# Fused four-layer transformer kernel: the second quantisation of the last layer, with block maxima, scales and rounding rearranged

## The chip, the cores and the metric

The kernel runs on one core of one Trainium2 chip. The metric is device time in microseconds (us), the median of three runs of the whole kernel, which is one launch: four attention layers and four feed-forward layers over 8 sequences of 128 positions with 512 features.

## The reference, cut to what matters

All that the change touches is in the last feed-forward layer, in the part behind the product of its gate and up projections. `h` holds 8 x 128 rows of 1376 features.

```python
def _fp8_block_qdq(v):                       # blocks of BLK = 16 features
    s = maximum(max(abs(vb)) / 448.0, 1e-08)
    q = (vb / s).astype(float8_e4m3fn).astype(float32) * s
def _quant_act(x2d, reorder_index, select_num):          # select_num = 128
    g = maximum(max(abs(x2d)) / (448.0 * 6.0), 1e-08)    # one g for all rows
    xr = (x2d / g)[:, reorder_index]
    normal = _fp8_block_qdq(xr[:, :n])
    outl = xr[:, n:]
    q1 = _fp8_block_qdq(outl)
    q2 = _fp8_block_qdq(outl - q1)
    return concatenate([normal, q1, q2], axis=1), g
h = silu(gate) * up
Am, gm = _quant_act(h, ri_mid, 128)
y = Am @ Wd.T * gm
x = x + tanh(g_ffn[3]) * y
```

The scale `gm` needs the largest value of all of `h`, so that nothing of this second quantisation can end before the last gate and up product has. The last 128 of the 1376 features get a second pass over what the first left of them. The kernel adds `q1` and `q2`, since both meet the same weights.

## The kernel before, in words

Each engine has a program of its own, written out in order, and the engines meet by semaphores alone. The order of work on an engine is that of the code, and a barrier parts the layers. `pairs` is a hardware loop that does two batches per turn, one for each value of `u` (the buffer). A batch `b` is one sequence of 128 rows, one row per partition.

The last layer (functions with the ending `_f3`) has two halves. In the first, for each batch, TensorE (`pe_f3`) turns the normalised input (L1787), reorders it (L1794), turns the quantised input (L1801), and multiplies by the gate and up weights in three chunks of 512, 512 and 352 features (`CH`, L1814). VectorE (`dve_f3`) quantises the input (`quant`, which calls `quant8`), and in `hidden` multiplies silu(gate) by up for each chunk (L1700) into the buffer `H`, and takes one maximum per row and batch (L1703). ScalarE (`act_f3`) does the silu (L1762) and copies. TensorE's third chunk of batch b waits until VectorE has done the first chunk of b (semaphore `s3_H`), since it writes the same PSUM bank.

Between the halves VectorE takes the maximum over the eight batches (L1719), GpSimd the maximum over all partitions (L1515), and `dve_scale` makes `gm` and its reciprocal.

In the second half, for each batch: VectorE quantises 1376 features in `quant_h`, that is in `quant8` (L1634 to L1672). This is a chain of dependent operations with a drain after each: block maxima (L1650), scales (L1653 to L1660), a multiplication by the inverse scales (L1662), `round8` (L1626 to L1632: exponent bits masked, made into a magic number, then added and taken away), a multiplication by the scales (L1666), and then the same for the last 128 features of what is left over (L1646, L1650 to L1671). TensorE turns the result in 11 blocks (`turn_h`, L1838), ScalarE copies the turned blocks from PSUM to SBUF (`QT_out`, L1777 and L1779), TensorE multiplies by the down weights (`down`, L1845, 11 products in float32, 22 instructions in the trace), VectorE adds to `X` (`add`, L1730), and SyncE stores 256 KB (L1861). TensorE's order is turn 0, down 0, turn 1, down 1, and so on. VectorE's is quantise 0, quantise 1, add 0, quantise 2, add 1, and so on. H, turned blocks and results have two buffers each. `f3_HT` is the copied block array, banks 6 and 7 hold the results.

Of the kernel before, what the change touches and what calls it, by code (L numbers as in the profile page):

```python
# [19 lines left out]
ALU = mybir.AluOpType  # L20
ACT = mybir.ActivationFunctionType
# [61 lines left out]
def build(nc, t, out):  # L83
    ctx = ExitStack()
    with ctx:
# [1532 lines left out]
        s3_AT, s3_ATo, s3_GU, s3_sl, s3_H = sem("f3_AT"), sem("f3_AT_out"), sem("f3_gateup"), sem("f3_silu"), sem("f3_H")  # L1618
        s3_Q, s3_QT, s3_QTo, s3_Y, s3_X = sem("f3_Q"), sem("f3_QT"), sem("f3_QT_out"), sem("f3_Y"), sem("f3_X")
        CH = [(0, 512), (512, 512), (1024, I3 - 1024)]  # L1620

# [52 lines left out]
        def dve_f3(dve):  # L1674
# [19 lines left out]
            def hidden(b, u, more=True):  # L1694
                for c, (at, w) in enumerate(CH):
                    r = (u + c) % 2
                    if c == 2 and more:
                        low(b + 2, u)
                    dve.wait_ge(s3_sl, b * 3 + (c + 1))
                    dve.scalar_tensor_tensor(out=H[:, ds(b * I3 + at, w)], in0=bank[:, 5 + 2 * r, 0:w], scalar=f3_g,  # L1700
                                             in1=f3_sl[r][:, 0:w], op0=ALU.mult, op1=ALU.mult).then_inc(s3_H, 1)
                dve.drain()
                dve.tensor_reduce(f3_am[:, ds(b, 1)], H[:, ds(b * I3, I3)], AX.X, ALU.max, apply_absolute_value=True)  # L1703
            middle(0, 0, True)
# [13 lines left out]
            dve.drain()  # L1718
            dve.tensor_reduce(f3_mx, f3_am, AX.X, ALU.max).then_inc(s3_am, 1)  # L1719
            dve_scale(dve, f3_gm, f3_rgm, 2)  # L1720
            dve.tensor_tensor(f3_tg, f3_gm, tcol[:, 7:8], ALU.mult)
            dve.drain()

            def quant_h(b, u):
                quant8(dve, H[:, ds(b * I3, I3)], f3_rgm, q8_A[u], I3).then_inc(s3_Q, 1)
                dve.drain()

            def add(b, u):
                dve.wait_ge(s3_Y, b + 1)
                dve.scalar_tensor_tensor(out=Xb(b), in0=bank[:, 6 + u, :], scalar=f3_tg, in1=Xb(b),  # L1730
                                         op0=ALU.mult, op1=ALU.add).then_inc(s3_X, 1)
            quant_h(0, 0)

            def last(b, u):
                quant_h(b + 1, 1 - u)
                add(b, u)
            last(0, 0)
            pairs(dve, 1, B - 1, last)
            add(B - 1, 1)

# [3 lines left out]
        def act_f3(act):  # L1744
# [29 lines left out]

            def QT_out(b, u):
                act.wait_ge(s3_QT, b + 1)
                act.activation(f3_HT[u][:, 0:1280].rearrange("p (a n) -> p a n", n=P),  # L1777
                               bank[:, 0:3, :].rearrange("p a (c n) -> p (a c) n", n=P)[:, 0:10, :], ACT.Copy)
                act.activation(f3_HT[u][0:IL, 1280:1408], bank[0:IL, 2, 256:384], ACT.Copy)  # L1779
                act.drain().then_inc(s3_QTo, 1)  # L1780
            pairs(act, 0, B, QT_out)

        def pe_f3(pe):
# [50 lines left out]
            def turn_h(b, u):  # L1834
                pe.wait_ge(s3_Q, b + 1)
                for i in range(IT):
                    h = height(i)
                    mm = pe.transpose(bank[0:h, i // 4, (i % 4) * P:(i % 4 + 1) * P], q8_A[u][:, i * P:i * P + h], eye[:, :])  # L1838
                mm.then_inc(s3_QT, 1)

            def down(b, u):
                pe.wait_ge(s3_QTo, b + 1)
                for i in range(IT):
                    h = height(i)
# [5 lines left out]

            def both(b, u):
                down(b, u)
                turn_h(b + 1, 1 - u)
            both(0, 0)
            pairs(pe, 1, B - 1, both)
            down(B - 1, 1)

# [139 lines left out]
```

## Time and profile before

| what | value |
|---|---|
| median of three runs | 2216.75 us |
| the three runs | 2216.61, 2216.75, 2221.14 us |
| span of the profiled execution, first to last instruction | 2220.1 us |
| TensorE busy (matmul) | 1858.9 us, 84% |
| VectorE busy | 1300.2 us, 59% |
| ScalarE busy | 574.2 us, 26% |
| GpSimd busy | 379.0 us, 17% |
| mean granted TensorE clock | 0.922 of full |

The profile is one execution. Its engines are PE (TensorE), PEld (TensorE's weight load), DVE (VectorE), ACT (ScalarE), POOL (GpSimd) and SP (SyncE). The time of the profiled execution outside the profiler is not given; its span lies between the median and the highest of the three runs. In a timeline each row has the start and the busy time in us, the engine, the line of the kernel, the operation, output and input, the count, and in brackets the idle time of the engine before it with what ended that. In a group row the busy us and the mean ns of one stand after the first bar, and after the second the idle us before all of them. A window row has the stretch, its length, the busy us (and instructions) of PE, PEld, DVE, ACT and POOL, then the granted clock (1.00 is 2.4 GHz, 0.50 is 1.2 GHz), the busy share of the DMA engines and GB/s.

### The profile page before, as it was taken

Reading aid. Unit: us, or ns where it says so; the run is one execution under the profiler, and the core shown is the slowest. Engines: PE = TensorE matmul, PEld = TensorE weight load, DVE = VectorE, ACT = ScalarE, POOL = GpSimd, SP = SyncE. Lnnn points to the kernel's source line nnn. Section 1 sums busy time; section 2 is a strip of 40 time slices with the busy share of each in tenths; the row PEclk is TensorE's granted clock in tenths of the full one; section 3 lists DMA queues with packets and bytes.
Section 4 is the critical chain, followed back from the end, with each engine's and each line's share of the span. In section 5 each row is a group of like instructions: output and inputs, shape, how many; then the busy total and the mean of one; then the engine's idle time right before and its main releaser. Section 6 shows DMA issues by size and latency. Waiting matters only on the chain.

```text
span 2220.1 us, 24643 instructions
## 1 busy us (share of the span) xinstructions
PE 1858.9 (84%) x7976; PEld 1253.7 (56%) x7976; DVE 1300.2 (59%) x2186; ACT 574.2 (26%) x1774; POOL 379.0 (17%) x300
## 2 busy tenths in 40 slices
PE   5999676999999988788599899898998956899587
PEld 2555353676667664344377677676776745455233
DVE  5899764363636363773744635636546475564686
ACT  1455363131313121221221312313213113111000
POOL 1444232210101000000413213122132123000000
PEclk9899786999999998899699999999999987999779
DMA  4000200001000100120011111111111023000000
GB/s 182 0 0 0 73 1 0 22 3 34 9 27 14 57 23 15 38 90 0 3 44 40 47 58 40 41 55 49 38 35 51 27 59 102 0 0 0 5 14 19
DMA packets 26112, 73.06 MB, mean 33 GB/s; under 512 B 3400, under 2 KB 8840, under 8 KB 22872
## 3 DMA queue, kind: packets, MB, share of 16 engines
q1 hardware_dynamic: 21432, 58.49, 7.6%
q0 software_dynamic: 4640, 14.09, 2.3%
q8 instruction: 18, 0.29, 0.1%
q14 instruction: 22, 0.18, 0.0%
HBM read 64.84 MB, written 7.73 MB: 33 GB/s over the span
## 4 chain that ended last, share of the span: by engine, by line
PE 55%; DVE 19%; issue 11%; DVEq 5%; ACTq 3%; ACT 2%; DMA 2%; POOL 2%; SPq 0%; POOLq 0%
PE bank L71 28%; PE bank L1814 7%; PE bank L893 4%; PE bank L836 4%; DVE slab L1084 2%; PE bank L871 2%; DVE small L424 2%; PE bank L1394 2%; ACTq L956 2%; DVE small L1076 1%; PE bank L1385 1%; DVEq L431 1%; DVE slab L1107 1%; DMA slab<-in_ctxT 1%; PE bank L1845 1%
## 5 line engine op out<-in xcount | busy, mean ns | idle before, releaser
L71 PE MATMUL bank<-x_part,x_part 128*128 128x512 f32 (+2 forms) x2176 | 619.3, 405 | 10.2 <-DVE X L1125 10.1
L71 PEld LDWEIGHTS bank<-x_part,x_part 128*128 128x128 f32 (+2 forms) x2176 | 401.4, 188 | 121.8 <-DVE X L1125 22.9
L986 POOL TENSOR_TENSOR x_part<-slab,x_part 128x2048 fp32r<-128x2048 f32 (+5 forms) x50 | 158.1, 3182 | 406.8 <-ACTq L923 406.0
L953 ACT ACTIVATE slab<-bank,small 128x128 f32<-128x128 f32 (+1 forms) x384 | 149.3, 401 | 187.7 <-DVE small L1076 186.5
L71 PE MATMUL bank<-x_part_-4096_65,x_part 128*128 128x512 f32 x512 | 165.6, 402 | 8.4 <-DVE slab L1055 6.7
L893 PE MATMUL bank<-slab 128*96 128x512 f32 (+1 forms) x256 | 129.6, 608 | 47.8 <-DVE slab L1107 47.8
L1814 PE MATMUL bank<-slab 128*128 128x512 f32 (+1 forms) x384 | 150.1, 548 | 0.7 <-ACT slab L1753 0.7
L836 PEld LDWEIGHTS bank<-slab 96*128 96x128 f32 (+1 forms) x1024 | 127.8, 193 | 25.3 <-issue 24.1
L1076 DVE TENSOR_REDUCE small<-bank 128x4 f32<-128x512 f32 (+1 forms) x96 | 83.1, 866 | 96.5 <-PE bank L836 96.5
L836 PE MATMUL bank<-slab 96*128 96x128 f32 (+1 forms) x1024 | 131.1, 277 | 0.0
L71 PE MATMUL bank<-x_part_-4096_49,x_part 128*96 128x512 f32 x384 | 124.8, 400 | 1.7 <-DVE x_part L1031 1.7
L1055 DVE TENSOR_SCALAR slab<-bank,cols 128x512 f32<-128x512 f32 x64 | 48.0, 751 | 129.7 <-PE bank L71 129.3
L1125 DVE SCALAR_TENSOR_TENSOR X<-bank,tcol,X 128x512 f32<-128x512 f32 x96 | 71.8, 748 | 86.4 <-PE bank L71 86.4
L71 PEld LDWEIGHTS bank<-x_part_-4096_65,x_part 128*128 128x128 f32 x512 | 98.0, 191 | 33.4 <-DVE slab L1055 7.2
L373 ACT ACTIVATE slab<-bank,small 128x128 f32<-128x128 f32 x256 | 90.5, 366 | 91.9 <-DVE small L424 91.9
L1814 PEld LDWEIGHTS bank<-slab 128*128 128x128 f32 x384 | 72.4, 190 | 71.7 <-issue 58.4
L943 ACT ACTIVATE slab<-bank 96x512 f32<-96x512 f32 (+1 forms) x32 | 19.0, 595 | 347.3 <-PE bank L71 346.7
L1084 DVE TENSOR_TENSOR slab<-slab,small 128x512 f32<-128x512 f32 (+1 forms) x96 | 103.8, 1081 | 7.5 <-issue 0.4
L696 POOL TENSOR_TENSOR slab<-slab,small 128x512 f32<-128x512 f32 (+1 forms) x24 | 25.5, 1062 | 445.7 <-DVE slab L692 445.7
L871 PE MATMUL bank<-eye,slab 128*128 128x128 f32 x512 | 74.3, 279 | 30.7 <-DVE slab L1084 30.6
L1845 PE MATMUL bank<-slab 128*128 128x512 f32 (+1 forms) x176 | 88.9, 666 | 12.1 <-ACTq L1780 12.1
L922 ACT ACTIVATE x_part<-slab 128x2048 fp32r<-128x2048 f32 (+5 forms) x50 | 62.9, 1306 | 120.7 <-DMA slab<-in_wo 108.8
(241 smaller groups left out, 2831.0 us busy)
## 6 DMA issues: line engine op xcount, KB each, us to landing
slab<-in_wq SPq DMA_DIRECT2D x8, 1024.0 KB, 4.8
slab<-in_wo SPq DMA_DIRECT2D x8, 1024.0 KB, 4.8
slab<-in_ctx SPq DMA_DIRECT2D x16, 256.0 KB, 2.7
slab<-in_ctxT SPq DMA_DIRECT2D x2, 2048.0 KB, 7.7
quantised_gate_up<-slab SPq DMA_DIRECT2D x16, 256.0 KB
slab<-in_wq SPq DMA_DIRECT2D x4, 768.0 KB, 4.3
slab<-in_wo SPq DMA_DIRECT2D x4, 768.0 KB, 5.4
X<-in_x SPq DMA_DIRECT2D x2, 1024.0 KB, 6.8
```

Source lines behind the costliest of these rows:

```text
L71: mm = pe.matmul(to, l, r, start=first and i == 0, stop=last and i == 2)
L373: act.activation(x0_E[r][:, h * P:(h + 1) * P], bank[:, r, h * P:(h + 1) * P], ACT.Exp, bias=nm0[r][:, h:h + 1], accum_out=sm0[r][:, h:h + 1])
L836: mm = pe.matmul(bank[:, 2 * (b % 2) + at // 512, at % 512:at % 512 + P], qT[0:HD, h, b * P:(b + 1) * P], kT[0:HD, s, b * P:(b + 1) * P], ...
L871: mm = pe.transpose(T[:, s, h * P:(h + 1) * P], Eb[b % 2][:, h * nk + s * P:h * nk + (s + 1) * P], eye[:, :])
L893: mm = pe.matmul(O_[0:HD, :], v[:, s, b, :], ET[b % 2][:, s * 512:(s + 1) * 512], start=(s == 0), stop=(s == nsrc - 1))
L953: act.activation(Eb[b % 2][:, at:at + nk], bank[:, 2 * (b % 2) + at // 512, at % 512:at % 512 + nk], ACT.Exp, bias=nm[b % 2][:, h:h + 1], ...
L986: pool.tensor_tensor(low_[0:n], w[0:n], high[0:n].bitcast(F32), ALU.subtract)
L1076: dve.tensor_reduce(nm[b % 2], flat(S[b % 2]).rearrange("p (h n) -> p h n", h=G), AX.X, ALU.max, negate=True).then_inc(s_mx, 1)
L1084: dve.tensor_tensor(e3, e3, rc[b % 2].unsqueeze(2).to_broadcast([P, G, nk]), ALU.mult).then_inc(s_EN, 1)
L1125: dve.scalar_tensor_tensor(out=X[:, b * D:(b + 1) * D], in0=Y_, scalar=tg(L), in1=X[:, b * D:(b + 1) * D], op0=ALU.mult, op1=ALU.add).then ...
L1814: mm = pe.matmul(bank[:, 4 + 2 * r + s_, 0:w], f3_AT[u][:, k * P:(k + 1) * P], w_[:, k, at:at + w], start=(k == 0), stop=(k == KC - 1))
L1845: mm = pe.matmul(bank[:, 6 + u, :], f3_HT[u][0:h, i * P:(i + 1) * P], wdT[0:h, i, :], start=(i == 0), stop=(i == IT - 1))
```

## The change: what it does

- In the first half, `hidden` takes 86 block maxima per row instead of one maximum, keeps them for all batches (`h_scale`), raises a copy to at least 1e-30 and makes its reciprocal (`h_inv`).
- The maximum over the batches is taken over these 8 x 86 values. Then all inverse scales are made by one operation (`h_inv` times 448, at most `f3_cap`) and all scales, negated, by two.
- `divide` multiplies a batch by its inverse scales, two batches ahead of the rest. ScalarE takes the magnitude (Abs, times 2^20) into a second buffer (`magnitude`), and the rounding is two operations with two inputs each instead of four. The last 128 features are treated in the same way: ScalarE's part of it stands at the head of `QT_out`.
- VectorE's `add` comes two batches later, and TensorE's `down` waits for the add that frees its bank.
- Each buffer of the second half (`h_U`, `h_M`, `h_A`, `h_O`, `h_OM`) is doubled and lies where the gate and up weights were.

```diff
--- before.py
+++ after.py
@@ -1617,6 +1617,15 @@
                                                     sem("f3_XR"), sem("f3_A"))
         s3_AT, s3_ATo, s3_GU, s3_sl, s3_H = sem("f3_AT"), sem("f3_AT_out"), sem("f3_gateup"), sem("f3_silu"), sem("f3_H")
         s3_Q, s3_QT, s3_QTo, s3_Y, s3_X = sem("f3_Q"), sem("f3_QT"), sem("f3_QT_out"), sem("f3_Y"), sem("f3_X")
+        s3_U, s3_M, s3_O, s3_OM = s0_xn, s0_qk_out, s0_v_out, s0_qkv
+        n_U, n_M, n_O, n_OM = B, B, B, B
+        NB3 = I3 // BLK
+        h_U, h_M, h_A = ([view((2 * k + i) * I3, I3) for i in range(2)] for k in range(3))
+        h_O, h_OM = ([view(6 * I3 + (2 * k + i) * SEL, SEL) for i in range(2)] for k in range(2))
+        h_os, h_oi = [small[:, 700 + 8 * i:708 + 8 * i] for i in range(2)], small[:, 716:724]
+        f3_cap = small[:, 724:725]
+        f3_late = FREE + 4 * I3 + 1024
+        h_scale, h_inv = view(f3_late, B * NB3), view(f3_late + B * NB3, B * NB3)
         CH = [(0, 512), (512, 512), (1024, I3 - 1024)]
 
         def round8(dve, v, n):
@@ -1700,7 +1709,13 @@
                     dve.scalar_tensor_tensor(out=H[:, ds(b * I3 + at, w)], in0=bank[:, 5 + 2 * r, 0:w], scalar=f3_g,
                                              in1=f3_sl[r][:, 0:w], op0=ALU.mult, op1=ALU.mult).then_inc(s3_H, 1)
                 dve.drain()
-                dve.tensor_reduce(f3_am[:, ds(b, 1)], H[:, ds(b * I3, I3)], AX.X, ALU.max, apply_absolute_value=True)
+                largest = h_scale[:, ds(b * NB3, NB3)]
+                inverse = h_inv[:, ds(b * NB3, NB3)]
+                dve.tensor_reduce(largest, blocks(H[:, ds(b * I3, I3)]), AX.X, ALU.max, apply_absolute_value=True)
+                dve.drain()
+                dve.tensor_scalar(inverse, largest, 1e-30, None, ALU.max)
+                dve.drain()
+                dve.reciprocal(inverse, inverse)
             middle(0, 0, True)
             middle(1, 1, True)
             low(0, 0)
@@ -1716,26 +1731,78 @@
             hidden(B - 2, 0, more=False)
             hidden(B - 1, 1, more=False)
             dve.drain()
-            dve.tensor_reduce(f3_mx, f3_am, AX.X, ALU.max).then_inc(s3_am, 1)
+            dve.tensor_reduce(f3_mx, h_scale, AX.X, ALU.max).then_inc(s3_am, 1)
             dve_scale(dve, f3_gm, f3_rgm, 2)
+            dve.tensor_scalar(f3_cap, f3_rgm, 1e8, None, ALU.mult)
             dve.tensor_tensor(f3_tg, f3_gm, tcol[:, 7:8], ALU.mult)
             dve.drain()
-
-            def quant_h(b, u):
-                quant8(dve, H[:, ds(b * I3, I3)], f3_rgm, q8_A[u], I3).then_inc(s3_Q, 1)
-                dve.drain()
+            dve.tensor_scalar(h_inv, h_inv, 448.0, f3_cap, ALU.mult, ALU.min)
+            dve.drain()
+
+            def divide(b, u):
+                dve.tensor_tensor(blocks(h_U[u]), blocks(H[:, ds(b * I3, I3)]), each(h_inv[:, ds(b * NB3, NB3)], P, NB3),
+                                  ALU.mult).then_inc(s3_U, 1)
+
+            def rounded(v, M):
+
+                dve.scalar_tensor_tensor(out=v, in0=M, scalar=1.5 * 2.0 ** 14, in1=v, op0=ALU.max, op1=ALU.add)
+                dve.drain()
+                dve.scalar_tensor_tensor(out=M, in0=M, scalar=1.5 * 2.0 ** 14, in1=v, op0=ALU.max, op1=ALU.subtract)
+                dve.drain()
+
+            def first_part(b, u, first):
+                dve.wait_ge(s3_M, b + (n_M + 1))
+                rounded(h_U[u], h_M[u])
+                if not first:
+                    dve.wait_ge(s3_QT, b - 1)
+                dve.tensor_tensor(blocks(h_A[u]), blocks(h_M[u]), each(h_scale[:, ds(b * NB3, NB3)], P, NB3), ALU.mult)
+                dve.drain()
+
+            def outlier(b, u):
+                dve.scalar_tensor_tensor(out=h_O[u], in0=H[:, ds(b * I3 + (I3 - SEL), SEL)], scalar=f3_rgm,
+                                         in1=h_A[u][:, I3 - SEL:I3], op0=ALU.mult, op1=ALU.subtract)
+                dve.drain()
+                dve.tensor_reduce(h_os[u], blocks(h_O[u]), AX.X, ALU.max, apply_absolute_value=True)
+                dve.drain()
+                dve.tensor_scalar(h_os[u], h_os[u], 1.0 / 448.0, 1e-8, ALU.mult, ALU.max)
+                dve.drain()
+                dve.reciprocal(h_oi, h_os[u])
+                dve.drain()
+                dve.tensor_tensor(blocks(h_O[u]), blocks(h_O[u]), each(h_oi, P, SEL // BLK), ALU.mult).then_inc(s3_O, 1)
+
+            def second_part(b, u):
+                dve.wait_ge(s3_OM, b + (n_OM + 1))
+                rounded(h_O[u], h_OM[u])
+                dve.tensor_tensor(blocks(h_OM[u]), blocks(h_OM[u]), each(h_os[u], P, SEL // BLK), ALU.mult)
+                dve.drain()
+                A = h_A[u][:, I3 - SEL:I3]
+                dve.tensor_tensor(A, A, h_OM[u], ALU.subtract).then_inc(s3_Q, 1)
 
             def add(b, u):
                 dve.wait_ge(s3_Y, b + 1)
                 dve.scalar_tensor_tensor(out=Xb(b), in0=bank[:, 6 + u, :], scalar=f3_tg, in1=Xb(b),
                                          op0=ALU.mult, op1=ALU.add).then_inc(s3_X, 1)
-            quant_h(0, 0)
-
-            def last(b, u):
-                quant_h(b + 1, 1 - u)
-                add(b, u)
-            last(0, 0)
-            pairs(dve, 1, B - 1, last)
+            divide(0, 0)
+            dve.tensor_scalar(h_scale, h_scale, f3_rgm, -1.0 / 448.0, ALU.mult, ALU.mult)
+            dve.drain()
+            dve.tensor_scalar(h_scale, h_scale, -1e-8, None, ALU.min)
+            divide(1, 1)
+            dve.drain()
+
+            def last(b, u, first=False, more=True):
+                first_part(b, u, first)
+                outlier(b, u)
+                if more:
+                    divide(b + 2, u)
+                second_part(b, u)
+                if not first:
+                    add(b - 2, u)
+            last(0, 0, True)
+            last(1, 1, True)
+            pairs(dve, 2, B - 2, last)
+            last(B - 2, 0, more=False)
+            last(B - 1, 1, more=False)
+            add(B - 2, 0)
             add(B - 1, 1)
 
         def pool_f3(pool):
@@ -1772,13 +1839,25 @@
             AT_out(B - 1, 1)
             silu(B - 1, 1, more=False)
 
-            def QT_out(b, u):
+            def magnitude(b, u):
+                act.wait_ge(s3_U, b + (n_U + 1))
+                act.activation(h_M[u], h_U[u], ACT.Abs, scale=2.0 ** 20).then_inc(s3_M, 1)
+
+            def QT_out(b, u, more=True):
+                act.wait_ge(s3_O, b + (n_O + 1))
+                act.activation(h_OM[u], h_O[u], ACT.Abs, scale=2.0 ** 20).then_inc(s3_OM, 1)
+                if more:
+                    magnitude(b + 2, u)
                 act.wait_ge(s3_QT, b + 1)
                 act.activation(f3_HT[u][:, 0:1280].rearrange("p (a n) -> p a n", n=P),
                                bank[:, 0:3, :].rearrange("p a (c n) -> p (a c) n", n=P)[:, 0:10, :], ACT.Copy)
                 act.activation(f3_HT[u][0:IL, 1280:1408], bank[0:IL, 2, 256:384], ACT.Copy)
                 act.drain().then_inc(s3_QTo, 1)
-            pairs(act, 0, B, QT_out)
+            magnitude(0, 0)
+            magnitude(1, 1)
+            pairs(act, 0, B - 2, QT_out)
+            QT_out(B - 2, 0, more=False)
+            QT_out(B - 1, 1, more=False)
 
         def pe_f3(pe):
             def turn(b, u):
@@ -1835,11 +1914,13 @@
                 pe.wait_ge(s3_Q, b + 1)
                 for i in range(IT):
                     h = height(i)
-                    mm = pe.transpose(bank[0:h, i // 4, (i % 4) * P:(i % 4 + 1) * P], q8_A[u][:, i * P:i * P + h], eye[:, :])
+                    mm = pe.transpose(bank[0:h, i // 4, (i % 4) * P:(i % 4 + 1) * P], h_A[u][:, i * P:i * P + h], eye[:, :])
                 mm.then_inc(s3_QT, 1)
 
-            def down(b, u):
+            def down(b, u, first=False):
                 pe.wait_ge(s3_QTo, b + 1)
+                if not first:
+                    pe.wait_ge(s3_X, b - 1)
                 for i in range(IT):
                     h = height(i)
                     mm = pe.matmul(bank[:, 6 + u, :], f3_HT[u][0:h, i * P:(i + 1) * P], wdT[0:h, i, :],
@@ -1848,11 +1929,13 @@
             pe.wait_ge(s3_H, 2 + 3 * B)
             turn_h(0, 0)
 
-            def both(b, u):
-                down(b, u)
+            def both(b, u, first=False):
+                down(b, u, first)
                 turn_h(b + 1, 1 - u)
-            both(0, 0)
-            pairs(pe, 1, B - 1, both)
+            both(0, 0, True)
+            both(1, 1, True)
+            pairs(pe, 2, B - 2, both)
+            both(B - 2, 0)
             down(B - 1, 1)
 
         def sp_f3(sp):
```

## Rows read from the trace of the kernel before

**Rows 1.** Windows: the first half, and the second half from its first turn.
```profile
1900.00:2067.00 167.00, 166.30 (x490) 88.44 (x489) 86.91 (x181) 25.52 (x39) 0.00 (x0) 1.00 0.00 0
2088.00:2217.00 129.00, 104.32 (x264) 49.88 (x264) 103.44 (x162) 11.18 (x16) 0.00 (x0) 0.85 0.04 14
```

**Rows 2.** Timeline of DVE; start, busy time, then the instruction.
```profile
2070.52 0.16 DVE L1719 TENSOR_REDUCE small<-small 128x1 f32<-128x8 f32 x1
2071.25 0.15 DVE L1496 TENSOR_SCALAR small<-small 128x1 f32<-128x1 f32 x1 [0.57 <-POOL small L1515]
2100.04 0.35 DVE L1646 SCALAR_TENSOR_TENSOR slab<-slab,small 128x128 f32<-128x128 f32 x1
2103.81 0.75 DVE L1730 SCALAR_TENSOR_TENSOR X<-bank,small,X 128x512 f32<-128x512 f32 x1
2104.48 1.58 DVE L1650 TENSOR_REDUCE small<-slab 128x86 f32 x1
2188.16 1.58 DVE L1650 TENSOR_REDUCE small<-slab 128x86 f32 x1
```

**Rows 3.** Timeline of PE in the second half, same columns.
```profile
2088.12 2.58 PE L1838 MATMUL bank<-eye,slab 128*128 128x128 f32 x11 [20.57 <-DVE slab L1671]
2092.22 11.50 PE L1845 MATMUL bank<-slab 128*128 128x512 f32 x22 [1.51 <-ACTq L1780]
2137.27 1.42 PE L1838 MATMUL bank<-eye,slab 128*128 128x128 f32 x11 [0.41 <-DVE slab L1671]
2140.20 11.40 PE L1845 MATMUL bank<-slab 128*128 128x512 f32 x22 [1.51 <-ACTq L1780]
2157.99 12.74 PE L1845 MATMUL bank<-slab 128*128 128x512 f32 x22 [1.51 <-ACTq L1780]
2204.07 1.42 PE L1838 MATMUL bank<-eye,slab 128*128 128x128 f32 x11 [1.54 <-DVE slab L1671]
2207.00 9.71 PE L1845 MATMUL bank<-slab 128*128 128x512 f32 x22 [1.51 <-ACTq L1780]
```

**Rows 4.** Windows in the second half, for the clock.
```profile
2095.80:2119.80 24.00, 19.05 (x52) 8.54 (x50) 21.34 (x36) 1.40 (x2) 0.00 (x0) 1.00 0.03 12
2119.80:2130.00 10.20, 8.23 (x18) 4.68 (x19) 8.95 (x12) 1.40 (x2) 0.00 (x0) 0.50 0.07 26
2140.20:2143.70 3.50, 3.50 (x4) 1.52 (x5) 3.20 (x5) 0.00 (x0) 0.00 (x0) 0.51 0.00 0
```

**Rows 5.** Groups by line and shape, 2068 to 2221 us.
```profile
L1632 DVE TENSOR_TENSOR slab<-slab 128x1376 f32<-128x1376 f32 x8 | 12.7, 1593 | 1.2 <-issue 0.8
L1628 DVE TENSOR_SCALAR slab<-slab 128x1376 f32<-128x1376 f32 x8 | 7.0, 877 | 0.6
L1657 DVE RECIPROCAL small<-small 128x86 f32<-128x86 f32 x8 | 5.5, 691 | 0.6
L1653 DVE TENSOR_SCALAR small<-small 128x86 f32<-128x86 f32 x8 | 2.1, 266 | 0.6
L1655 DVE TENSOR_SCALAR small<-small 128x86 f32<-128x86 f32 x8 | 1.6, 206 | 0.6
L1632 DVE TENSOR_TENSOR slab<-slab 128x128 f32<-128x128 f32 x8 | 2.3, 293 | 0.6
L1628 DVE TENSOR_SCALAR slab<-slab 128x128 f32<-128x128 f32 x8 | 1.8, 228 | 0.6
```

**Rows 6.** Groups by line and shape of ACT, whole span.
```profile
L922 ACT ACTIVATE x_part<-slab 128x1536 fp32r<-128x1536 f32 x4 | 5.9, 1474 | 6.3 <-DVEq L165 6.3
```

**Rows 7.** Line L1762 alone; least, median, most ns.
```profile
L1762 ACT ACT_TABLE_LOAD  x3: 1283/1283/1283, 1899.9 to 1985.7; - x3
```

**Rows 8.** Timelines of DVE, then PE, in the first half.
```profile
1955.10 0.75 DVE L1700 SCALAR_TENSOR_TENSOR slab<-bank,small,slab 128x512 f32 x1 [0.31 <-issue]
...
1958.48 4.90 PE L1814 MATMUL bank<-slab 128*128 128x352 f32 x16
```

**Rows 9.** Groups by line and shape of DVE, whole span.
```profile
L1084 DVE TENSOR_TENSOR slab<-slab,small 128x512 f32<-128x512 f32 x64 | 61.7, 964 | 5.1 <-issue 0.4
```

## The prediction

> **What bounds the kernel now.** I read the windows by engine first, then the timelines of VectorE and TensorE in the second half, then the windows again for the clock.
>
> The first half is TensorE's: in the 167 us from 1900 on it is busy for 166.3, at the full clock [rows 1]. The second half, 129 us, has it busy for 104.3 at a mean clock of 0.85, and VectorE for 103.4 [rows 1]. The reader is to see which of the two sets the pace. VectorE starts a batch's block maxima at 2104.48 and again, five batches on, at 2188.16: 83.68 / 5 = 16.74 us per batch [rows 2]. TensorE needs less: at the full clock its turn takes 1.42, it then waits 1.51 for ScalarE's copy, and the down product takes 9.71. From 2204.07 to 2207.00 + 9.71 = 2216.71 that is 12.64 us, with nothing between [rows 3]. So VectorE's chain of dependent operations sets the pace, and TensorE waits for it at five of the seven turns after the first, as in the two rows with a wait of 0.41 and 1.54 [rows 3].
>
> These waits cost a second time. The granted clock is 1.00 from 2095.8 to 2119.8, and 0.50 for the 10.2 us behind, after TensorE had stood idle for some 3.9 us; after the shorter wait at 2137.27 it is 0.51 from 2140.2 to 2143.7 [rows 4]. The down product then takes 11.40, and 12.74 in a longer spell, instead of 9.71 [rows 3]. Because VectorE sets the pace these spells are hidden today; they count once TensorE does.
>
> **The change, part by part.**
>
> VectorE per batch. A drain costs about 0.08 between two operations (0.6 us of idle time before eight) [rows 5]. Removed: the block maximum 1.58 + 0.08 [rows 2]; the two products with the global scale 2 x 0.34, the scale 0.28, the reciprocal 0.77 [rows 5]; of the rounding, two one-input operations at 0.877 (L1626 has the time of L1628) and two two-input ones at 1.593, with drains 5.26, become two two-input ones, 3.35: 1.91 less. For 128 features the same is 4 operations of 0.228 and 0.293 (1.36 with drains), against two of 0.293 (0.74): 0.62 less [rows 5]. The sum removed is 1.66 + 0.68 + 0.28 + 0.77 + 1.91 + 0.62 = 5.92. The batch goes from 16.74 to 10.8 us. The whole-width product with the inverse scales stays (now `divide`), as does the add.
>
> No row shows a scalar_tensor_tensor with 1376 SBUF inputs. Below it is bounded by the one-input 0.877, above by 2.2, the rate of a slower stretch (second rival). I take 1.593, the same shape with two inputs [rows 5], nearest since both read two tensors. The ends move the batch to 9.4 and 12.0, still below 12.64.
>
> So the bound changes hands: TensorE's 12.64 per batch is next, and VectorE has 1.8 us to spare. ScalarE's new work: one Abs of 1376 and one of 128 per batch. A copy of 1536 from SBUF takes 1.474 [rows 6], so the large one takes under that (I take 1.35) and both under 3, where ScalarE is busy for 1.4 us in a period of 12.64. It stands ahead of the copy of the same batch in ScalarE's queue, and the copy waits for TensorE's turn, which comes after VectorE's second part, itself behind `divide`. So the large Abs has the second part (about 1.5 us by the operations above) and the turn (1.42) to finish in: cost nothing. If that cover were gone, it would cost up to 1.35 per batch.
>
> The other new wait is VectorE's for the small Abs: it stands behind the previous batch's copy in ScalarE's queue. Behind VectorE's wait are the second part, the add and the next batch. With TensorE as the bound, VectorE gets it as the down product of the batch before starts; it needs some 2 us more, and that product lasts 9.71. Cost nothing, 7 us to spare. `down` waits for the add two batches back, which VectorE issues right behind the second part, ahead of the copy: nothing. The same buffer is written by `first_part` only when its last turn is over, which is a batch earlier: nothing. Stores start two batches later but the last one as before; the end behind the last add stays.
>
> ScalarE's table load takes 1.283, and line L1762, the silu, shows three, the last at 1985.7, none behind it [rows 7]. The Trainium skill, "ScalarE: Activation LUTs", section "Table sets: the hidden batching unit", says that cheap functions, abs and copy among them, are in every set, so that a switch between them loads nothing. By that rule the term is zero; no row here has an Abs. Were it wrong, it is the third rival.
>
> The first half gains, per batch, a maximum with a constant (0.206 + 0.08) and a reciprocal (0.691 + 0.08): 1.05 us on VectorE [rows 5]. Its next deadline is the first chunk: done at 1955.10 + 0.75 = 1955.85, wanted by TensorE's third chunk at 1958.48 [rows 8]. 2.6 us to spare, so nothing; above, with 0.3 us of issue time at each of three operations, 2.0, nothing either. For the last batch it is bare.
>
> The stretch between the halves is bare, with TensorE idle. Added: those 1.05; the final maximum over 688 values instead of 8, at 1.04 ns each (from 1.593 and 0.293) 0.71 more than the 0.16 of now [rows 2, 5]; `f3_cap` 0.16, like the 0.15 of its kind [rows 2]; `h_inv`, a one-input operation on 688 at 0.52 ns each, 0.58 with a pointer scalar (0.266 against 0.206) + 0.08; the two on `h_scale` 1.26; `divide` of batch 1, 1.67, and of batch 2, 1.59. Sum 7.1. Removed: the 5.92 of above, of the first batch. Net +1.2, between 0.5 (issue gaps of now go) and 2.2 (as many again).
>
> **The sum.** Before, from the first turn at 2088.12 to the end of the last product at 2216.71: 128.6 us [rows 3]. After: first turn to first product 4.10; the first product at the low clock in part, 11.50 to 12.74 [rows 3], I take 12.1; then 7 x 12.64 = 88.5. Together 104.7, 23.9 less. Then come low spells: every turn is now followed by the 1.51 of idle time alone. The gap at 2105 lies in a stretch at 1.00 [rows 4], the one before 2207.00 left its product at 9.71 though 1.54 of idle time stood ahead of the turn [rows 3], and a third, at 2172, is like them. The one with 0.41 ahead of it lost 11.40 - 9.71 = 1.69. I take one spell in seven, 1.7; the ends are 0 and 3, so 0 to 5.1. Sum: 23.9 - 1.7 - 1.2 = 21.0 us less. The span of the profiled execution would go from 2220.1 to 2199.1. It lies 3.4 above the median, and the same difference off the median of 2216.75 gives 2195.8, so **2196**. Ends of this case: with 0.5, 11.50 and no spell 24.0 less than now plus nothing lost, about 2192; with 2.2, 12.74 and three spells 2201.
>
> **The rivals.**
>
> The clock. The turn and the gap come in every batch, so each may cost a spell. For it: one of four such gaps did, and all long ones. Against: the three others. Six spells more at 1.69 give 2206, and at the 3.03 of the long ones (12.74 - 9.71) [rows 3] 7 x 3.03 - 1.7 = 19.5 more, 2215. The Trainium skill, "TensorE: Matmul & The Clock Gate", section "A second HAM failure mode: psum-queue depth-cycling", tells of a kernel in which short idle times between groups of matmuls made the clock swing. By that rule every batch would pay, 2206 or later; the trace agrees with it in one gap of four.
>
> VectorE stays the bound. A 128 x 512 product with a broadcast took 964 ns in the attention stage [rows 9], where 293 + 384 x 1.04 = 692 is this stage's rate [rows 5]: two-input operations can be slower. Four of 1.593 per batch at 964 / 692 give 10.8 + 2.5 = 13.3, 0.7 over TensorE: 7 x 0.7 = 5, so 2201. Against: the eight products of the same kind in this stage average 1593 with next to no spread, and GpSimd is idle here (0.00 in the windows [rows 1]).
>
> A table load per switch between Abs and copy. If it falls between the turn and the copy, 8 x 1.28 = 10.3 [rows 7]: 2206. Against: copy and silu alternate in the first half with only three loads.
>
> The other side: the ring. VectorE waits for the small Abs, which waits behind the copy, which waits for the turn, which waits for VectorE. If this lets only one batch run at a time, a batch costs 10.8 + 12.64 = 23.4 us, and 7 x 10.8 more is 76: 2271, slower than now. It decides from 3.0 us of exposed wait per batch (21.0 / 7). For it: each engine takes its instructions in the order written. Against: by the order worked out above, VectorE's first part and `divide` of the next batch stand ahead of that wait, and only some 2 us behind it.
>
> The change does less than it says if the first half runs late: 2.6 us of cover lost and 1 us more per batch would give 8 more, 2204.
>
> **How the numbers follow.** Forecast 0.72; clock in every batch 0.12; VectorE the bound 0.06; table loads 0.03; first half late 0.02; the ring 0.04, and 0.01 for something that eats all of it. Only the ring is slower. Faster 0.95, same 0.01, slower 0.04, where 0.2% (4.4 us) is what a measurement of this kernel can tell from no change. The range takes the forecast's own 2192 to 2201 and reaches into the clock and VectorE cases: 2191 to 2205.
>
> **What would show it.** Right: L1845's start to start about 12.7 us, VectorE idle before its small rounding or its add, two STT of about 1.59 per batch, no table load behind 2070, the first turn about 1.2 us later than now, TensorE in the first half as busy as before. Wrong: TensorE waiting for VectorE at the turns (VectorE bound or ring), a clock of 0.5 behind each turn, or a longer first half.

## The result, and the profile after

The changed kernel took 2192.98 us (median of 4 runs, 2191.66 to 2195.63), the kernel before 2217.07 (median of 4). The ratio is 0.9888, with a 95% interval of 0.9874 to 0.9902: about 25 us less. (The 2216.75 of the table before is the median of the first three of these four runs.) The prediction was 2196, with 2191 to 2205 as range.

The page of the changed kernel, span and first two engines:

```profile
span 2192.4 us, 24548 instructions
PE 1841.4 (84%) x7976; PEld 1245.3 (57%) x7976; DVE 1266.1 (58%) x2134; ACT 586.9 (27%) x1790; POOL 379.6 (17%) x300
```

The timeline of TensorE in the second half of the changed kernel (L1917 turns, L1926 products), which answers to [rows 3]:

```profile
2086.20 2.58 PE L1917 MATMUL bank<-eye,slab 128*128 128x128 f32 x11 [20.72 <-DVE slab L1779]
2090.29 11.39 PE L1926 MATMUL bank<-slab 128*128 128x512 f32 x22 [1.51 <-ACTq L1855]
2101.52 1.36 PE L1917 MATMUL bank<-eye,slab 128*128 128x128 f32 x11
2104.40 9.71 PE L1926 MATMUL bank<-slab 128*128 128x512 f32 x22 [1.51 <-ACTq L1855]
...
2166.81 9.71 PE L1926 MATMUL bank<-slab 128*128 128x512 f32 x22 [1.51 <-ACTq L1855]
2176.36 1.37 PE L1917 MATMUL bank<-eye,slab 128*128 128x128 f32 x11
2179.23 9.71 PE L1926 MATMUL bank<-slab 128*128 128x512 f32 x22 [1.51 <-ACTq L1855]
```

No turn after the first has a bracket: TensorE no longer waits for VectorE. What is left is the wait for ScalarE's copy, 1.51 to 1.59 us per batch, and every product but the first takes 9.71. The window behind the first product shows the clock at 1.00 throughout, where [rows 1] has 0.85:

```profile
2094.00:2190.00 96.00, 84.06 (x249) 40.49 (x247) 55.85 (x89) 17.95 (x25) 0.00 (x0) 1.00 0.05 20
```

The timeline of VectorE in the changed kernel: first the stretch between the halves, then the last operation of batch 1 (L1779, which TensorE's turn waits for), then one batch.

```profile
2066.11 0.58 DVE L1709 SCALAR_TENSOR_TENSOR slab<-bank,small,slab 128x352 f32<-128x352 f32 x1 [3.85 <-ACT slab L1829]
...
2069.49 0.87 DVE L1734 TENSOR_REDUCE small<-slab 128x1 f32<-128x688 f32 x1
...
2072.35 1.59 DVE L1743 TENSOR_TENSOR slab<-slab 128x1376 f32<-128x1376 f32 x1
2073.86 0.57 DVE L1786 TENSOR_SCALAR slab<-slab,small 128x688 f32<-128x688 f32 x1
2074.51 0.52 DVE L1788 TENSOR_SCALAR slab<-slab 128x688 f32<-128x688 f32 x1
2074.94 1.58 DVE L1743 TENSOR_TENSOR slab<-slab 128x1376 f32<-128x1376 f32 x1
...
2095.10 0.29 DVE L1779 TENSOR_TENSOR slab<-slab 128x128 f32<-128x128 f32 x1
...
2107.05 1.58 DVE L1748 SCALAR_TENSOR_TENSOR slab<-slab 128x1376 f32<-128x1376 f32 x1
2108.70 1.59 DVE L1750 SCALAR_TENSOR_TENSOR slab<-slab 128x1376 f32<-128x1376 f32 x1
...
2117.25 0.29 DVE L1748 SCALAR_TENSOR_TENSOR slab<-slab 128x128 f32<-128x128 f32 x1 [1.77 <-ACT slab L1848]
...
2119.22 1.58 DVE L1748 SCALAR_TENSOR_TENSOR slab<-slab 128x1376 f32<-128x1376 f32 x1
```

One batch is 12.17 us (from 2107.05 to 2119.22), of which 1.77 is a wait for the small magnitude: VectorE's own time is 10.4. The groups of the two new kinds of work (mean ns behind the busy us):

```profile
L1748 DVE SCALAR_TENSOR_TENSOR slab<-slab 128x1376 f32<-128x1376 f32 x8 | 12.7, 1584 | 0.1
L1844 ACT ACTIVATE slab<-slab 128x1376 f32<-128x1376 f32 x8 | 10.7, 1342 | 11.5 <-DVE slab L1743 11.5
```

Since executions of one kernel differ by some us in the 1900 us that nobody changed, I compare traces by two stretches: **bare**, from the start of VectorE's last chunk of the first half (2066.11) to the first turn (2086.20), and **stage**, from there to the end of the last product (2188.94). For the other kernels both are read from the same rows of their traces.

| kernel | bare | stage | both |
|---|---|---|---|
| before | 19.9 | 128.6 | 148.5 |
| changed | 20.1 | 102.7 | 122.8 |

25.7 us of the difference are there. The two profiled spans differ by 27.7; the other 2.1 lie ahead of the first row above (2068.18 against 2066.11). That row also moves between kernels whose code ahead of it is the same: it starts at 2059.17 in the shorter start and at 2068.89 in the long gap, both below. So I give no cause for the 2.1.

### The profile page after: what moved, and what is told of

Read it like the earlier page. It is cut to its first block, busy times and chain, and to the rows that moved or that the text cites. A ratio compares the mean times of both kernels' runs of the same rounds, so it can differ in the third digit from the quotient of the medians.

```text
span 2192.4 us, 24548 instructions
## 1 busy us (share of the span) xinstructions
PE 1841.4 (84%) x7976; PEld 1245.3 (57%) x7976; DVE 1266.1 (58%) x2134; ACT 586.9 (27%) x1790; POOL 379.6 (17%) x300
## 4 chain that ended last, share of the span: by engine, by line
PE 58%; DVE 16%; issue 11%; DVEq 5%; ACT 3%; ACTq 3%; DMA 2%; POOL 2%; SPq 0%; POOLq 0%
PE bank L71 29%; PE bank L1893 7%; PE bank L893 4%; PE bank L1926 4%; PE bank L836 4%; DVE slab L1084 2%; PE bank L871 2%; DVE small L424 2%; ACTq L956 2%; PE bank L1394 2%; DVE small L1076 1%; PE bank L1385 1%; DVEq L431 1%; DVE slab L1107 1%; DMA slab<-in_ctxT 1%
## 5 line engine op out<-in xcount | busy, mean ns | idle before, releaser
L71 PE MATMUL bank<-x_part,x_part 128*128 128x512 f32 (+2 forms) x2176 | 619.1, 405 | 10.2 <-DVE X L1125 10.1
L1893 PE MATMUL bank<-slab 128*128 128x512 f32 (+1 forms) x384 | 150.1, 548 | 0.7 <-ACT slab L1820 0.7
L1926 PE MATMUL bank<-slab 128*128 128x512 f32 (+1 forms) x176 | 79.3, 607 | 12.4 <-ACTq L1855 12.4
```

Of the source, the lines that this page charges most:

```text
L71: mm = pe.matmul(to, l, r, start=first and i == 0, stop=last and i == 2)
L1893: mm = pe.matmul(bank[:, 4 + 2 * r + s_, 0:w], f3_AT[u][:, k * P:(k + 1) * P], w_[:, k, at:at + w], start=(k == 0), stop=(k == KC - 1))
L1926: mm = pe.matmul(bank[:, 6 + u, :], f3_HT[u][0:h, i * P:(i + 1) * P], wdT[0:h, i, :], start=(i == 0), stop=(i == IT - 1))
```

## Experiments

All numbers of "both" below compare with 148.5 (before) and 122.8 (changed). Ratios are to the kernel before. Bare and stage come from one execution each. Where nothing ahead of the first turn was changed, bare is 20.1 in every trace (changed kernel, long and middle gap, turn ahead, add one batch later). The first product, which runs in part at the low clock, takes 11.1 to 12.5 us from trace to trace, so a stage is good to about 1 us. The diffs are cut to the lines that matter; drains are left out of most, and so is what follows on the other engines.

**Rounding in four operations again.**

```diff
-                dve.scalar_tensor_tensor(out=v, in0=M, scalar=1.5 * 2.0 ** 14, in1=v, op0=ALU.max, op1=ALU.add)
-                dve.scalar_tensor_tensor(out=M, in0=M, scalar=1.5 * 2.0 ** 14, in1=v, op0=ALU.max, op1=ALU.subtract)
+                dve.tensor_single_scalar(M.bitcast(I32), v.bitcast(I32), 0x7F800000, ALU.bitwise_and)
+                dve.tensor_scalar(M, M, 2.0 ** -6, 1.5 * 2.0 ** 20, ALU.max, ALU.mult)
+                dve.tensor_tensor(v, v, M, ALU.add)
+                dve.tensor_tensor(M, M, v, ALU.subtract)
```

> The changed kernel with one part undone: the rounding is four operations on VectorE again (exponent bits masked, magic number made, added, taken away), and ScalarE makes no magnitude. Theory A (TensorE's chain of turn, copy and down product, 12.46 us per batch in the changed kernel's trace, is the bound, and VectorE needs 10.45 of it, 12.18 from small rounding to small rounding less the 1.77 of waiting): VectorE goes to 10.45 + 1.91 + 0.62 = 13.0, so the batch goes to about 13.0, 7 x 0.5 = 4 us, and the bare stretch before the first turn gets 2.5 longer: the span is about 6 us above the changed kernel, near 2199. Rival B (VectorE still sets the pace): 8 x 2.5 = 20 us more, near 2213.

(ScalarE's magnitudes are gone too.) Ratio 0.988 (0.9864 to 0.9897), bare 23.2, stage 102.95, both 126.1: 3.3 more in the trace, 3.1 of it bare. The ratio can't tell this kernel from the changed one; the trace can, by its bare stretch. Four of VectorE's batches took 13.3 to 13.6 us, more than TensorE's 12.46, and yet no turn waited. What theory A left out is VectorE's lead, the time by which a quantised batch is ready ahead of its turn. In the changed kernel batch 1 is ready at 2095.4, and the first turn and product, at the low clock, keep TensorE until 2101.5: 6.1 us. Here, with the longer rounding, the lead at batch 1 is 3.5 us (ready at 2103.17, turn at 2106.66). It shrinks by some 0.7 per batch to 0.7 at batch 5 (ready at 2155.90, turn at 2156.57), and then grows again, since the last two batches have no division ahead and take 11.35. VectorE's rows, then TensorE's, for batches 1 and 5:

```profile
2102.88 0.29 DVE L1782 TENSOR_TENSOR slab<-slab 128x128 f32<-128x128 f32 x1
2155.61 0.29 DVE L1782 TENSOR_TENSOR slab<-slab 128x128 f32<-128x128 f32 x1
2106.66 1.36 PE L1914 MATMUL bank<-eye,slab 128*128 128x128 f32 x11
2156.57 1.36 PE L1914 MATMUL bank<-eye,slab 128*128 128x128 f32 x11
```

**Scales per batch again.**

```diff
             def divide(b, u):
+                dve.tensor_reduce(largest, blocks(H[:, ds(b * I3, I3)]), AX.X, ALU.max, apply_absolute_value=True)
+                dve.tensor_scalar(inverse, largest, 1e-30, None, ALU.max)
+                dve.reciprocal(inverse, inverse)
+                dve.tensor_scalar(inverse, inverse, 448.0, f3_cap, ALU.mult, ALU.min)
+                dve.tensor_scalar(largest, largest, f3_rgm, -1.0 / 448.0, ALU.mult, ALU.mult)
+                dve.tensor_scalar(largest, largest, -1e-8, None, ALU.min)
```

> The changed kernel with the other part undone: the first half takes one maximum per row as in the kernel before, and block maxima, reciprocal and both scales are made per batch in the second half, ahead of each division; the two-operation rounding with ScalarE's magnitude stays. Theory A: VectorE goes to 10.45 + 3.7 = 14.1 us per batch and becomes the bound: 7 x 1.7 = 12 us; three divisions with their scales stand before the first turn, 3 x 3.7, less 3.5 us of work that is no longer done there for all batches at once: 7.5 more. Together about 19 us above the changed kernel, near 2212. Rival C (most of the gain came from the rounding, the scales being hidden): within 5 us of the changed kernel.

Ratio 0.9922 (0.9899 to 0.9945), bare 27.0, stage 105.1, both 132.1: 9.3 more. The bare part is 6.9, with 7.5 expected. The stage grew by 2.4, not 12: the lead again, 2.8 us at batch 1 (ready at 2104.51, turn at 2107.28) and 0.4 at batch 3. TensorE's timeline shows when it ran out, with waits at the turns of batches 4 and 5 only:

```profile
2132.20 1.36 PE L1918 MATMUL bank<-eye,slab 128*128 128x128 f32 x11
...
2145.67 1.42 PE L1918 MATMUL bank<-eye,slab 128*128 128x128 f32 x11 [0.82 <-DVE slab L1783]
...
2159.53 1.42 PE L1918 MATMUL bank<-eye,slab 128*128 128x128 f32 x11 [1.15 <-DVE slab L1783]
```

So with the order of work as changed, either part alone already gives most: 148.5 to 132.1 with the rounding alone, to 126.1 with the scales alone, to 122.8 with both. A kernel with the new order and neither part was not run.

**One and three dummy operations** per batch, ahead of the wait for the small magnitude:

```diff
                     divide(b + 2, u)
+                for _ in range(1):      # or 3
+                    dve.tensor_tensor(q8_U, H[:, 0:I3], H[:, 0:I3], ALU.add)
+                    dve.drain()
```

> The changed kernel with one more VectorE operation per batch in the second half, a sum of 1376 values into an unused buffer (1.59 + 0.08 us), ahead of the wait for ScalarE's small magnitude. Theory A: VectorE has 2.0 us per batch to spare, so that the batch stays at 12.46, and only the first, which is bare, costs 1.7: near 2195. Rival B (VectorE is the bound or nearly so): 8 x 1.67 = 13 us more.

> As the kernel with one more operation, but with three (5.0 us per batch). Theory A: VectorE becomes the bound at 10.45 + 5.0 = 15.45 us per batch: 5.0 + 7 x 3.0 = 26 us above the changed kernel, near 2219, and TensorE waits some 3 us at each turn, with its clock at the lower level for part of the time, which costs nothing since VectorE sets the pace. Rival B: 8 x 5.0 = 40 us more.

One: ratio 0.9887 (0.9864 to 0.9909), bare 21.8, stage 103.6 (0.9 more, which is the first product at 12.27), and no turn waits: VectorE has the 1.7 us to spare, rival B falls. Three: ratio 0.9954 (0.9939 to 0.997), bare 25.1, stage 115.9, both 141.0, 18 more instead of 26. VectorE now sets the pace up to batch 5: from batch 2 on it has one ready every 15.3 to 15.7 us, with 15.45 expected. The expectation took that pace for all seven; but batch 1 still has a lead of 2.1 us, and the last two batches, without division, are ready before TensorE is. The long products of [rows 3] are back behind the waits:

```profile
2137.22 2.61 PE L1920 MATMUL bank<-eye,slab 128*128 128x128 f32 x11 [2.60 <-DVE slab L1779]
2141.41 12.34 PE L1929 MATMUL bank<-slab 128*128 128x512 f32 x22 [1.58 <-ACTq L1858]
```

**A longer gap, and a middle one,** between turn and product, by copying all or 512 of the turned columns twice:

```diff
                 act.activation(f3_HT[u][0:IL, 1280:1408], bank[0:IL, 2, 256:384], ACT.Copy)
+                act.drain()
+                act.activation(f3_HT[u][:, 0:512], bank[:, 0, :], ACT.Copy)      # middle; long: all of 0:1280
```

> The changed kernel with ScalarE's copy of the turned blocks done twice, so that TensorE stands idle for some 2.8 us instead of 1.51 between each turn and its product. Theory A (TensorE's chain is the bound): 8 x 1.3 = 10 us more, near 2203, if the clock stays at its upper level. Rival D (a gap like this lowers the granted clock, as the gap with 0.41 ahead of it did in the kernel before): each spell costs 1.7 more, 7 of them 12, so near 2215. If VectorE were the bound, the added time would be under 5 us.

> The changed kernel with 512 columns of ScalarE's copy done twice, so that TensorE's idle time between turn and product is about 2.2 us, between the changed kernel's 1.51 (product always at 9.71 behind the first) and the 2.8 of the run with the whole copy doubled (11.1 to 12.8 every time). If the loss of clock sets in gradually with the gap, some products are at 9.71 and some above 11, by where in the stretch the gap falls: 8 x 0.7 = 5.4 us plus 1.5 for each low spell. If it sets in at once, all seven are above 11 (16 us more) or none (5.4 more).

The long one gave back all that the change brought: ratio 0.9994 (0.9981 to 1.0006), both 146.9. 10.5 us of the 24 are the copies (8 x 1.31), the rest is the clock: every product is long, and the granted clock is 0.87 over the seven batches.

```profile
2127.74 11.16 PE L1929 MATMUL bank<-slab 128*128 128x512 f32 x22 [2.90 <-ACTq L1858]
...
2142.99 11.40 PE L1929 MATMUL bank<-slab 128*128 128x512 f32 x22 [2.89 <-ACTq L1858]
2106.00:2215.00 109.00, 88.95 (x232) 42.21 (x232) 46.93 (x75) 25.26 (x31) 0.00 (x0) 0.87 0.05 17
```

The middle one (one execution) stands between: of the seven products behind the first, two are long. Both is 131.2, 8.4 more: 8 x 0.67 = 5.4 for the copies and 3.4 for the two long products, less 0.3 since its first product took 11.10.

```profile
2131.16 9.71 PE L1928 MATMUL bank<-slab 128*128 128x512 f32 x22 [2.25 <-ACTq L1857]
...
2144.32 11.40 PE L1928 MATMUL bank<-slab 128*128 128x512 f32 x22 [2.26 <-ACTq L1857]
```

With 1.51 to 1.59 none of seven is long, in the changed kernel and in six others of this section; with 2.18 to 2.26 two of seven; with 2.8 to 2.9 all. The clock rival of the prediction was real, and 1.3 us of copy away. The Trainium skill, "TensorE: Matmul & The Clock Gate", section "A second HAM failure mode: psum-queue depth-cycling", tells of a kernel in which frequent short idle times between groups of matmuls made the clock swing; the rows of the long and the middle gap agree, those at 1.51 to 1.59 show no swing.

The length of the idle time alone does not decide. With a wait ahead of the turn added to the gap behind it, 0.41 + 1.51 in the kernel before was followed by a long product [rows 3] and 1.54 + 1.51 was not, nor were 0.82 + 1.59 and 1.15 + 1.58 in the kernel with scales per batch. What else decides stays open.

**The turn ahead,** in two sets of banks, so that the copy runs beside a product:

```diff
             def both(b, u, first=False):
-                down(b, u, first)
                 turn_h(b + 1, 1 - u)
+                down(b, u, first)
-            both(0, 0, True)
+            down(0, 0, True)
+            turn_h(1, 1)
```

> The changed kernel with the turned blocks in two sets of three PSUM banks and TensorE's order changed from the third batch on: turn b+1 stands before down b, so that ScalarE's copy runs beside a down product. Theory A: TensorE's batch falls from 12.46 to 1.36 + 9.6 = 11.0 us, just over VectorE's 10.45; the second and third batch wait for VectorE at the start. About 7 us less than the changed kernel, near 2186. Rival B (VectorE at 12 us or more per batch): no gain, or up to 2 us slower since the order makes down b wait for the quantisation of b+1.

Ratio 0.985 (0.9834 to 0.9867), bare 20.1, stage 95.8, both 115.9: 6.9 less than the changed kernel, about the 7 expected. A batch of TensorE is 10.65, with no gap:

```profile
2139.65 1.36 PE L1917 MATMUL bank<-eye,slab 128*128 128x128 f32 x11
2140.86 9.61 PE L1926 MATMUL bank<-slab 128*128 128x512 f32 x22
2150.30 1.36 PE L1917 MATMUL bank<-eye,slab 128*128 128x128 f32 x11
```

**The same with GpSimd's division.**

```diff
+                pool.wait_ge(s3_O, b + (n_O - 1))       # pool_f3
+                pool.tensor_tensor(blocks(h_U[u]), blocks(H[:, ds(b * I3, I3)]), each(...), ALU.mult).then_inc(s3_U, 1)
```

> As the kernel with the turn ahead, and the division of each batch by its scales is done by GpSimd instead of VectorE. The trace has 1.06 us for a 128x512 product of GpSimd, so about 2.7 us for 1376. Theory E: VectorE falls to 8.9 us per batch, but TensorE stays at 11.0; the bare stretch before the first turn loses two divisions of VectorE (3.2) and its first one takes 1.1 longer: 2 us less than with the turn ahead alone, near 2184. Rival F (VectorE and GpSimd slow each other when both read SBUF, as the attention stage's 964 against 692 ns hints): VectorE's two-input operations go up by some 40% beside each 2.7 us of GpSimd, and the gain of the bare stretch is lost: no faster than with the turn ahead.

Ratio 0.9906 (0.9885 to 0.9927), bare 28.3, stage 99.8: 12 us worse than without. Rival F was right, and stronger than put: not a slowdown of 40%, but VectorE's operation with two SBUF inputs stands still until GpSimd's is over. GpSimd's row and VectorE's, and VectorE's same operation for batch 6, for which GpSimd has nothing left to divide:

```profile
2087.93 2.53 POOL L1806 TENSOR_TENSOR slab<-slab 128x1376 f32 x1 [7.16 <-DVE slab L1766]
...
2088.00 2.60 DVE L1743 SCALAR_TENSOR_TENSOR slab<-slab 128x128 f32<-128x128 f32 x1 [0.38 <-ACT slab L1849]
...
2157.56 0.29 DVE L1743 SCALAR_TENSOR_TENSOR slab<-slab 128x128 f32<-128x128 f32 x1 [0.37 <-ACT slab L1849]
```

This operation takes 0.29 alone. It took 2.59 or 2.60 in five of the six batches with a GpSimd product beside it; in the sixth, where it came late, 0.31. The Trainium skill, "SBUF — State Buffer", section "SBUF: two separate sides", says so: one of the two holds the shared ports for its whole instruction and the other blocks. The trace agrees: VectorE's operation starts 0.07 behind GpSimd's, at 2088.00, and ends 0.14 behind it, at 2090.60 against 2090.46. The bare stretch grew by 8.2, and 6.0 of it is a delay: GpSimd's first product began at 2075.75, and VectorE's last step for it had ended at 2069.73. What GpSimd did in between no row shows.

**Dummies in the first half,** behind the new reciprocal:

```diff
                 dve.reciprocal(inverse, inverse)
+                for _ in range(2):
+                    dve.drain()
+                    dve.tensor_tensor(q8_U, H[:, ds(b * I3, I3)], H[:, ds(b * I3, I3)], ALU.add)
```

> The changed kernel with two more VectorE operations per batch in the first half (2 x 1.67 us, sums of 1376 values into a buffer that is free at that time), behind the new reciprocal. Theory A for the first half (the added operations of the change are hidden by the time between VectorE's first chunk, done at 1976.02 in the changed kernel, and TensorE's third chunk that waits for it at about 1977.8, so 1.7 us are left): 3.3 - 1.7 = 1.6 us per batch over seven batches, 11, and 3.3 bare at the end: 15 us more, near 2208. Rival: cover is much larger (the quantised input is what counts, with 7 us to spare): only the 3.3 at the end, near 2196.

Ratio 0.9956 (0.9942 to 0.9971), some 15 us above the changed kernel by the ratios, as theory A had it; its rival had 3.3. TensorE's waits from 1900 to 2078 (total, times, longest) name the deadline that the prediction named, and 10.2 / 6 = 1.7 is the overflow of 1.6; bare grew by 3.7:

```profile
PE bank L1896 <- DVE slab L1709: 10.2, 6, 1.8
```

**The division at its use; the add one batch later.**

```diff
-                if more:
-                    divide(b + 2, u)
                 second_part(b, u)
                 if not first:
                     add(b - 2, u)              # the other kernel: add(b - 1, 1 - u)
+                if more:
+                    divide(b + 1, 1 - u)
```

> The changed kernel with the look-ahead taken away: VectorE divides batch b+1 at the end of batch b, right before it is used, and ScalarE takes its magnitude ahead of the copy of batch b. VectorE then waits for the large magnitude, 1.35 us and two hand-overs, in every batch, and for the small one without a division to cover it. Theory A: 10.45 + 1.5 = 12.0, plus up to 0.5 at the small one, which is about TensorE's 12.46: the batch grows by 0 to 0.5 us and the start by nothing (one division less, one magnitude more): 0 to 4 us above the changed kernel. Rival G (the look-ahead is what made the change work, the three engines forming a ring without it): 2 us or more per batch, 14 us more.

> The changed kernel with VectorE's add of a batch one batch later instead of two, as in the kernel before. VectorE then waits for the down product of the batch before, and the next batch's first part stands behind that wait. Theory A: from the end of that product VectorE needs 0.75 + 5 + 1.6 + 1.6 us and then 1.4 behind the copy, 10.4, and TensorE gives it 12.46: no change beyond 0.5 us per batch, near 2193. Rival G: the wait joins the ring and costs 1 us or more per batch, 2200 or later.

Ratios 0.9869 (0.9846 to 0.9892) and 0.9867 (0.984 to 0.9893), not told apart from the changed kernel; both 121.9 and 122.9. Division at use has 1.9 less bare, since two divisions fewer stand ahead of the first turn, and 1.0 more stage, as much as its first product (12.38) is longer. In neither does a later turn wait. Neither the look-ahead nor the late add is needed by itself at this pace: the ring did not close. With both taken away the kernel was not run.

**A shorter start,** on the turn ahead: one division less ahead of the first turn, and down 1 before turn 2.

```diff
+            down(1, 1, True)
+            turn_h(2, 0)
-            both(1, 1, True)
```

> A version meant to beat both: the kernel with the turn ahead (second try at TensorE's order: turn 0, down 0, turn 1, down 1, turn 2, and only then turn b+1 before down b), and with one division less before the first turn (batch 1 is divided where batch 2 was, batch 2 right behind the first quantised batch). Theory A: the bare stretch goes from 20.1 to 18.2 us (the run that divided at use had 18.15), the second product no longer waits 3.6 us for the third batch and keeps the clock: some 1.5 less in the stage of 95.8. Span 3.5 us below the kernel with the turn ahead, near 2181 to 2182. Rival B (VectorE's 10.45 us per batch against TensorE's 10.65 takes all of it back as a later third and fourth turn): only the 1.9 of the bare stretch or nothing.

2182.61 against 2219.51: ratio 0.9845 (0.9827 to 0.9863), the lowest ratio, but not told apart from the turn ahead (0.985). Bare 19.2, stage 97.5, both 116.7 against 115.9. My 18.2 was misread: that run had two divisions less. The 0.9 won came back, with more, as a wait of the turn of batch 3, rival B's way. TensorE's turn, then VectorE's wait ahead of it:

```profile
2111.39 2.61 PE L1924 MATMUL bank<-eye,slab 128*128 128x128 f32 x11 [3.39 <-DVE slab L1779]
2109.94 0.29 DVE L1748 SCALAR_TENSOR_TENSOR slab<-slab 128x128 f32<-128x128 f32 x1 [1.94 <-ACT slab L1851]
```

VectorE, in turn, had waited 1.94 for a magnitude that stands in ScalarE's queue behind the copy of batch 2. Both versions with the turn ahead in which VectorE divides beat both kernels.

## Why the prediction was right, point by point

- VectorE sets the pace before, TensorE after: right. One and three dummies bracket VectorE's spare time between 1.7 and 5.0 us; by its wait for the small magnitude in batches 3 to 5 it is 1.8 to 2.3.
- VectorE's batch 10.8: measured 10.4. The operation with no row, taken at 1.593, is 1.584 to 1.593; the magnitude, taken at 1.35, is 1.342. No table load stands behind 2070.
- TensorE's batch 12.64: measured 12.43 to 12.50. A turn starts 0.16 ahead of the modelled end of the product before it (2104.40 + 9.71 = 2114.11, next turn 2113.95 in the changed kernel), which the one uninterrupted piece that I read could not show. 7 x 0.18 = 1.3.
- First half: cover enough, right, and its edge lies where [rows 8] put it.
- Bare +1.2: measured +0.15, below the 0.5 that I gave as its lower end. I put a drain behind each operation; where the code has none, the next starts 0.08 before the end of the one ahead (2072.35 + 1.59, next at 2073.86), four times, and an issue gap of 0.45 in the first batch of before is gone.
- First product 12.1: 11.39, below its lower end of 11.50, and in part luck: the same product took 12.27 with one dummy and 12.38 with the division at its use. One low spell, 1.7: none.
- Together 21.0 + 1.3 + 1.05 + 0.7 + 1.7 = 25.8, against 25.7 in the traces. The misses all went one way, and two of them left their bounds. The 24.0 that I took as the most that the forecast could give was passed in the traces, and about reached by the medians (24.1). So the mechanism was right and the gain was put too low, by 3 us in the medians and 4.7 in the traces. 2216.75 less the 25.7 of the traces is 2191.05, the very edge of the range: that the time fell 2 us inside it is in part luck.
- The rivals: the clock, given 0.12, did not come, but the long gap shows it as the nearest danger. The ring and VectorE as bound are out by the one dummy and the two reorderings, a late first half by TensorE's timeline: in the changed kernel no third chunk waits for VectorE. What the price of VectorE as bound left out is the lead: "0.7 over TensorE: 7 x 0.7 = 5" would have cost nothing in the stage, as the four-operation rounding showed with 13.3 to 13.6 us per batch.

## What to carry to other kernels

When work leaves the engine that sets the pace, price the result by the next engine's chain, gaps included, and by the lead that the first one has at the start. Here a lead of 3.5 us at batch 1 hid that VectorE's next four batches took 2.8 us more than TensorE's, and one of 2.8 us ran out at batch 4, when VectorE's three had taken 3.7 more. Then look at the gaps left in TensorE's chain, since their cost is not their length alone; moving ScalarE's copy beside the product bought 6.9 us. An idle GpSimd was no help here for an operation with SBUF inputs, since VectorE works on two SBUF inputs at the same time.

## What the runs showed of the hardware that I had not expected

- A repeated gap between turn and product lowered the clock in more batches the longer it was: 0 of 7, 2 of 7 and 7 of 7 products were long at 1.5, 2.2 and 2.85 us (2.2 in one execution only). Each long one costs 1.4 to 3.0 us. The length alone did not decide, as the waits ahead of turns show.
- VectorE's 128 x 128 operation of 0.29 us took 2.60 beside a GpSimd product of 2.53.
- GpSimd's first product came 6.0 us after its last input was ready, behind the maximum over partitions. Not explained.
